# Experts' stage: gates spread four at a time, one bias matmul, gate arithmetic on GpSimd

**Profile.** How to read it: one execution, slowest core, us unless ns; L and a number is a source line. 1 busy time by engine, 2 the same in 40 slices (tenths; PEclk the granted TensorE clock), 3 DMA queues, 4 the chain that set the end, 5 groups by cost and what they waited for, 6 DMA issues and landing times. The chain is left out here.

```text
span 2127.0 us, 63103 instructions; the slowest of 8 cores (2104.2 to 2127.0 us)
## 1 busy us (share of the span) xinstructions
PE 1816.4 (85%) x27614; PEld 1181.8 (56%) x27614; DVE 1444.0 (68%) x2705; ACT 1039.8 (49%) x1615; POOL 858.7 (40%) x795
## 2 busy tenths in 40 slices
PE   6688888888888888778986989989999789999994
PEld 2344444444444444334466888878888466655662
DVE  2599999999999999947846444455555445444551
ACT  3799999999999999521121000060000234333440
POOL 0499999999999999910024000000022000000000
PEclk9899999999999999989987999999999989999996
DMA  2332223222222333030031020020000431222134
GB/s 71 88 73 70 71 71 71 71 74 71 76 71 73 79 74 75 21 113 1 0 106 41 4 68 4 4 48 4 4 4 4 91 131 40 60 82 57 47 68 98
DMA packets 88822, 121.04 MB, mean 57 GB/s; under 512 B 26305, under 2 KB 53185, under 8 KB 87362
## 3 DMA queue, kind: packets, MB, share of 16 engines
q1 hardware_dynamic: 68146, 87.37, 15.9%
q10 hardware_dynamic: 20400, 29.63, 5.0%
HBM read 96.00 MB, written 20.97 MB: 55 GB/s over the span
## 5 line engine op out<-in xcount | busy, mean ns | idle before, releaser
L874 POOL TENSOR_TENSOR mamba_h<-mamba_h,mamba_c_rep 128x512 f32<-128x512 f32 x512 | 639.5, 1277 | 11.8 <-POOL mamba_carry L865 2.7
L769 DVE TENSOR_TENSOR_SCAN mamba_h<-mamba_decay,mamba_carry,mamba_inject 128x512 f32<-128x512 f32 x512 | 619.6, 1263 | 24.4 <-ACT mamba_decay L673 23.8
L1365 PE MATMUL sweep_bank<-sweep_state,sweep_taps 128*128 128x64 bf16 x13500 | 457.4, 194 | 57.4 <-DVE sweep_state L1463 25.3
L1365 PEld LDWEIGHTS sweep_bank<-sweep_state,sweep_taps 128*128 128x128 bf16 x13500 | 426.2, 98 | 91.0 <-DVE sweep_state L1463 67.9
L486 PEld LDWEIGHTS mamba_inject<-sb_ident,mamba_prod 128*128 128x128 f32 x2048 | 242.5, 145 | 343.8 <-DVE mamba_h L769 228.2
L486 PE MATMUL mamba_inject<-sb_ident,mamba_prod 128*128 128x128 f32 x2048 | 326.2, 287 | 97.2 <-DVE mamba_h L769 84.3
L673 ACT ACTIVATE mamba_decay<-mamba_dt_rep,sb_a_log 128x512 f32<-128x512 f32 x512 | 350.4, 710 | 21.2 <-DMA mamba_dt_rep<-dt_kept 12.0
L1876 PE MATMUL spectral_product_bank<-spectral_x,sb_matrices 128*32 128x256 f32 x4096 | 264.2, 382 | 0.8 <-DVE spectral_x L2028 0.8
L663 ACT ACTIVATE mamba_prod<-mamba_dtu_t,mamba_b_t 128x256 f32<-128x256 f32 x512 | 234.7, 495 | 6.2 <-PE mamba_inject L486 5.7
L1463 DVE SCALAR_TENSOR_TENSOR sweep_state<-sweep_bank,wide 128x64 bf16<-128x64 f32 x250 | 60.1, 241 | 241.5 <-PE sweep_bank L1365 241.5
L1535 POOL TENSOR_TENSOR sweep_taps_rest<-sb_sweep,sweep_taps 128x1152 f32<-128x1152 f32 x4 | 9.5, 2372 | 376.3 <-ACT sweep_taps L1492 376.3
(11 more groups left out here) (256 smaller groups left out, 2271.2 us busy)
## 6 DMA issues: line engine op xcount, KB each, us to landing
mamba_dt_rep<-dt_kept SPq DMA_DIRECT2D x128, 256.0 KB, 6.4
mamba_c_rep<-c_kept ACTq DMA_DIRECT2D x64, 256.0 KB, 3.7
dt_kept<-mamba_dt SPq DMA_DIRECT2D x16, 512.0 KB, 3.2
sweep_table<-in_forward SPq DMA_DIRECT2D x2, 3072.0 KB, 14.9
fwd<-in_forward ACTq DMA_DIRECT2D x16, 384.0 KB, 4.5
spectral_inv<-in_backward SPq DMA_DIRECT2D x16, 384.0 KB, 4.0
sweep_raw<-in_m_all SPq DMA_DIRECT2D x4, 1024.0 KB, 12.7
uhat<-products SPq DMA_DIRECT2D x3, 1024.0 KB, 7.1
```

Source lines behind the costliest of these rows:

```text
L769: nc.vector.tensor_tensor_scan(h[:, state_at(U, n)], decay[:, (GROUPS * U + n) % DECAYS], inject[:, (GROUPS * U + n) % 3], carry[:, v, n:n ...
L874: nc.gpsimd.tensor_tensor(h[:, at], h[:, at], c_rep[:, U % 2, j], ALU.mult).then_inc(weighed, 1)
L1365: mm = nc.tensor.matmul(out, taps[:, k % 2, q, j], state[:, slot, part, j:j + SIDE], start=False, stop=(part == 2 and j == KERNEL - 1))
```

**Old kernel.**

| | us |
|---|---|
| median of 3 runs | 2145.42 |
| lowest, highest | 2122.28, 2212.7 |
| profiled execution, its own time | 2128.8 |
| its span on the slowest core (cores 2104.2 to 2127.0) | 2127.0 |
| first instruction of the experts' stage, first of the norm after it | 964.3, 1062.7 |
| busy over the span: PE, DVE, ACT, POOL | 1816.4, 1444.0, 1039.8, 858.7 |

**Reference program.**

```python
def _L0_ffn_ref(x, router_w, router_b, expert_w, expert_b):
    router_probs = softmax(x @ router_w + router_b, axis=-1)
    top_p, top_i = jax.lax.top_k(router_probs, 2)
    top_p = top_p / jnp.sum(top_p, axis=-1, keepdims=True)
    expert_out = jnp.einsum('bnd,edc->bnec', x, expert_w) + expert_b
    gathered = jnp.take_along_axis(expert_out, top_i[..., None], axis=2)
    return jnp.einsum('bnk,bnkc->bnc', top_p, gathered)
...
t = _to_tokens(x)                                   # (4, 4096, 128)
t = t + _L0_ffn_ref(_ln_t(t), router_w, router_b, expert_w, expert_b)
```

**Modification.**

- The gate parts of a token are written four times, once to each block of 32 columns, so that after the turn each group of 32 partitions holds all of them. Four experts' spreads are then issued one behind the other, each with a contraction over 32 rows of its own row group and a bank of its own.
- The bias's three bfloat16 parts lie in three row groups of one matrix, and one matmul replaces three.
- PE routes tile j+2 and DVE chooses its experts during tile j; before it was tile j+1. The turn comes after the second expert instead of after the fifth.
- Eight of DVE's small operations on a tile (weighting, adding and splitting the gates) are now GpSimd's, on the same shapes, with the three writes of the split four times as wide.
- The products have eight buffers instead of four, and the result is added to the residual at the start of the next tile.
- At the start of the stage the first router matmuls no longer wait for the bias's parts.

```diff
-        gated = s.sb("gated", [C, RING, NT])
-        bias_part = s.sb("bias_part", [C, 3, C], BF16)
+        gated = s.sb("gated", [C, EXPERTS, NT])
+        bias_part = s.sb("bias_part", [C, C], BF16)
+        bias_split = s.sb("bias_split", [C, 2, C], BF16)
...
             def turn(j):
-                pe.wait_ge(step, ROUTER * (j + 1))
+                if j >= TILES:
+                    return
+                pe.wait_ge(split_made, 5 * (j + 1))
+                if j:
+                    pe.wait_ge(gates_ready, j)
...
-            def spread(j, slot, e):
-                if e == 0:
-                    pe.wait_ge(gates_ready, j + 1)
-                g = EXPERTS * j + e
-                pe.wait_ge(gated_ready, g + 1)
-                nc.tensor.matmul(gate_bank[:, e % RING], w["pick"][:, e], gates_t[:, slot],
-                                 start=True, stop=True).then_inc(gate_spread, 1)
-
-            def expert(j, slot, e):
-                pe.wait_ge(gated_ready, EXPERTS * j + e + RING + 1)
-                nc.tensor.matmul(out_bank[:, slot], w["expert"][:, e], gated[:, e % RING],
+            def spread(j, first):
+                if j >= TILES:
+                    return
+                pe.wait_ge(gates_ready, j + 1)
+                if j or first:
+                    pe.wait_ge(gated_ready, EXPERTS * j + first)
+                for r in range(COPIES):
+                    rows = slice(32 * r, 32 * (r + 1))
+                    mm = nc.tensor.matmul(gate_bank[:, r], w["pick"][rows, first + r], gates_t[rows, j % 2],
+                                          start=True, stop=True)
+                mm.then_inc(gate_spread, 1)
+
+            def bias(j):
+                if j >= 2:
+                    pe.wait_ge(added, j - 1)
+                nc.tensor.matmul(out_bank[:, j % 2], bias_part[:], gates_t[:, j % 2],
+                                 start=True, stop=False, skip_group_check=True)
+
+            def expert(j, e):
+                pe.wait_ge(gated_ready, EXPERTS * j + e + 1)
+                nc.tensor.matmul(out_bank[:, j % 2], w["expert"][:, e], gated[:, e],
                                  start=False, stop=(e == EXPERTS - 1), skip_group_check=True).then_inc(mixed, 1)
 
-            def bias(j, slot):
-                pe.wait_ge(added, j + 1)
-                for part in range(3):
-                    nc.tensor.matmul(out_bank[:, slot], bias_part[:, part], gates_t[:, slot],
-                                          start=(part == 0), stop=False, skip_group_check=True)
-
-            pe.sem_inc(mixed, RING)
-            pe.sem_inc(turned, 1)
-            pe.wait_ge(set_up, 6)
-            route(0, 0)
+            route(0)
+            route(1)
+            pe.wait_ge(set_up, 8)
             turn(0)
-            spread(0, 0, 0)
-            spread(0, 0, 1)
-            for i in range(TILES // 2):
-                for slot in range(2):
-                    j = 2 * i + slot
-                    route(j + 1, 1 - slot)
-                    bias(j, slot)
-                    for e in range(EXPERTS):
-                        if e + 2 < EXPERTS:
-                            spread(j, slot, e + 2)
-                        else:
-                            spread(j + 1, 1 - slot, e + 2 - EXPERTS)
-                        expert(j, slot, e)
-                        if e == 4:
-                            turn(j + 1)
+            spread(0, 0)
+            for j in range(TILES):
+                route(j + 2)
+                bias(j)
+                spread(j, HALF)
+                for e in range(HALF):
+                    expert(j, e)
+                    if e == 1:
+                        turn(j + 1)
+                spread(j + 1, 0)
+                for e in range(HALF, EXPERTS):
+                    expert(j, e)
...
+            copy(0)
+            copy(1)
             ratios(0)
-            gate_rows(0, 0)
-            for i in range(TILES // 2):
-                for slot in range(2):
-                    j = 2 * i + slot
-                    act.wait_ge(routed, j + 1)
-                    copy(i + slot, 1 - slot)
-                    ratios(j + 1)
-                    gate_rows(j + 1, 1 - slot)
+            copy(2)
+            ratios(1)
+            gate_rows(0)
+            for j in range(TILES):
+                ratios(j + 2)
+                copy(j + 3)
+                gate_rows(j + 1)
...
-                if part == 3:
-                    dve.wait_ge(step, done + 16)
-                    for r in range(2):
-                        nc.vector.tensor_tensor(hot[:, r], hot[:, r], share[:, :, r:r + 1].to_broadcast(lanes),
-                                                ALU.mult).then_inc(step, 1)
-                    dve.wait_ge(step, done + 18)
-                    nc.vector.tensor_tensor(gates[:], hot[:, 0], hot[:, 1], ALU.add).then_inc(step, 1)
-                    dve.wait_ge(turned, j + 1)
-                    high, mid, low = (split[:, :, EXPERTS * p:EXPERTS * (p + 1)] for p in range(3))
-                    dve.wait_ge(step, done + 19)
-                    nc.vector.tensor_copy(high, gates[:]).then_inc(step, 1)
-                    dve.wait_ge(step, done + 20)
-                    nc.vector.tensor_tensor(rest[:, 0], gates[:], high, ALU.subtract).then_inc(step, 1)
-                    dve.wait_ge(step, done + 21)
-                    nc.vector.tensor_copy(mid, rest[:, 0]).then_inc(step, 1)
-                    dve.wait_ge(step, done + 22)
-                    nc.vector.tensor_tensor(rest[:, 1], rest[:, 0], mid, ALU.subtract).then_inc(step, 1)
-                    dve.wait_ge(step, done + 23)
-                    nc.vector.tensor_copy(low, rest[:, 1]).then_inc(step, 1)
...
+                if j:
+                    dve.wait_ge(gates_made, j)
+                dve.wait_ge(chosen, done + 10)
...
+            def gate(j, e):
+                if j >= TILES:
+                    return
+                dve.wait_ge(gate_spread, 2 * j + e // HALF + 1)
+                if j:
+                    dve.wait_ge(mixed, EXPERTS * (j - 1) + e + 1)
+                nc.vector.tensor_tensor(gated[:, e], xn[:, tile_cols(j)], gate_bank[:, e % HALF],
+                                        ALU.mult).then_inc(gated_ready, 1)
+
+            def add(j):
+                dve.wait_ge(mixed, EXPERTS * (j + 1))
+                tile = x[:, tile_cols(j)]
+                nc.vector.tensor_tensor(tile, tile, out_bank[:, j % 2], ALU.add).then_inc(added, 1)
...
+            choose(0)
+            weigh(0)
+            choose(1)
...
+            for p, rest_of in enumerate((w["bias"], bias_rest[:, 0], bias_rest[:, 1])):
+                rows = slice(32 * p, 32 * (p + 1))
+                nc.vector.tensor_copy(bias_part[rows], rest_of[rows]).then_inc(set_up, 1)
+            for e in range(HALF):
+                gate(0, e)
+                if e == 1:
+                    weigh(1)
+            for j in range(TILES):
+                if j:
+                    add(j - 1)
+                for e in range(HALF, EXPERTS):
+                    gate(j, e)
+                choose(j + 2)
+                for e in range(HALF):
+                    gate(j + 1, e)
+                    if e == 1:
+                        weigh(j + 2)
+            add(TILES - 1)
+        @block.gpsimd
+        def _(pool):
+            def make_gates(j):
+                lanes = [C, SUB, EXPERTS]
+                pool.wait_ge(chosen, CHOSEN * (j + 1))
+                if j:
+                    pool.wait_ge(split_made, 5 * j)
+                for r in range(2):
+                    nc.gpsimd.tensor_tensor(hot[:, r], hot[:, r], share[:, :, r:r + 1].to_broadcast(lanes),
+                                            ALU.mult).then_inc(hot_made, 1)
+                pool.wait_ge(hot_made, 2 * (j + 1))
+                nc.gpsimd.tensor_tensor(gates[:], hot[:, 0], hot[:, 1], ALU.add).then_inc(gates_made, 1)
+
+            def split_gates(j):
+                lanes = [C, SUB, COPIES, EXPERTS]
+                parts = split[:].rearrange("p k (r w) -> p k r w", r=COPIES)
+                high, mid, low = (parts[:, :, :, EXPERTS * p:EXPERTS * (p + 1)] for p in range(3))
+                done = 5 * j
+                if j:
+                    pool.wait_ge(turned, j)
+                pool.wait_ge(gates_made, j + 1)
+                nc.gpsimd.tensor_copy(high, gates[:].unsqueeze(2).to_broadcast(lanes)).then_inc(split_made, 1)
+                pool.wait_ge(split_made, done + 1)
+                nc.gpsimd.tensor_tensor(rest[:, 0], gates[:], high[:, :, 0], ALU.subtract).then_inc(split_made, 1)
+                pool.wait_ge(split_made, done + 2)
+                nc.gpsimd.tensor_copy(mid, rest[:, 0].unsqueeze(2).to_broadcast(lanes)).then_inc(split_made, 1)
+                pool.wait_ge(split_made, done + 3)
+                nc.gpsimd.tensor_tensor(rest[:, 1], rest[:, 0], mid[:, :, 0], ALU.subtract).then_inc(split_made, 1)
+                pool.wait_ge(split_made, done + 4)
```

(169 more changed lines are left out.)

**Predicted.** TensorE was taken to bound the experts' stage: a tile from 10.81 to about 8.6 us, 2.1 less in each of eight tiles, 17 us. About 16 us off a fast level mostly near 2130 gave 2117 us, range 2098 to 2143.

**Outcome.** New time over old: 0.9951, so close to no change.

| | before | after |
|---|---|---|
| median of 21 runs, us | 2129.87 | 2120.0 |
| lowest, us | 2122.28 | 2113.39 |
| profiled execution: its own time, span of its slowest core, us | 2128.8, 2127.0 | 2121.0, 2119.2 |
| the experts' stage, median of the eight cores of the profiled execution, us | 99.1 | 90.0 |

The ratio is 0.9951, with a 95% interval of 0.9931 to 0.9970: 0.5% faster, about 10 us. In these two executions it differs by 1.2 us at most between cores, where the whole span differs by 16 to 23, so the experiments are judged by it.

What follows compares the result with a forecast made beforehand.

Steps and rivals of the forecast that it cites:

- TensorE sets the pace, and four spreads run side by side: Experts' stage: TensorE busy 10.88 of 11.00 us; on four row groups eight spreads cost two, 1.3 us less a tile.
- GpSimd's chain is at most 3.9 us and fits: GpSimd's eight gate operations, at most 0.48 us each, take under 3.9 us; their loop about 8.3 us against 8.6.
- The way to slower that was feared: GpSimd's small strided operations with hand-overs take about 0.9 us each; loop 11.5 us against 10.8, time 2138 us.
- VectorE needs about 7.6 us a tile and stays below TensorE: Experts' stage: without its 1.6 us for weighting and splitting gates, VectorE needs about 7.6 us a tile, below TensorE.
- A tile takes 0.81 + 0.21 + 0.43 + 6.88 + 0.3, about 8.6 us: TensorE's tile: router 0.81, one bias matmul 0.21, spreads 0.43, experts 6.88, turn and idle 0.3; before, 10.81 us.
- what was to go (0.43, 1.3 and 0.2): Savings a tile: two bias matmuls 0.43 us, spreads side by side 1.3, idle around the turn 0.2.
- 2.1 us in each of eight tiles: Experts' stage: each of eight tiles takes 2.1 us less, 17 us in all.
- The longer first chain is given back by the router: First tile: GpSimd's unhidden chain costs about 2 us more than VectorE's, regained as the router skips waiting for bias parts.
- Without overlap of the row groups 1.3 us a tile comes back and 7 us is saved: Spreads in the experts' stage: if row groups do not overlap, 1.3 us a tile returns and about 7 us is saved.

**Why the prediction was right, and which of its terms were wrong.**

The main cause of the measured 0.5% is that TensorE, which paces the experts' stage, needs less time for the gates, 0.33 us for four spreads instead of 0.86, and that VectorE was relieved enough to let it. A tile of 512 tokens went from 10.81 to 9.91 us (start of a router block to the start of the next), and the stage from 99.1 to 90.0 (first copy of ScalarE to the first matmul of the next norm, median of the cores). Both parts are needed. With all four spreads put on one row group a group took 0.96 us instead of 0.33 and the stage 101.6. With GpSimd's eight operations put back on VectorE, in one piece between a tile's second and third product, the stage took 99.3: nothing of the gain was left.

The forecast was 2117 us, within 2%, about 16 us less, 17 of them in the stage; measured are 2120.0 us and about 10 less (6 to 15 by the interval), 9.1 in the stage. So the direction was right, and the gain was forecast 1.6 times too large for the kernel and 1.9 times for the stage. That the time itself came within 3 us is in part luck: 16 us off the 2129.87 of the kernel before would be 2114. Point by point:

- TensorE sets the pace, and four spreads run side by side. Right: four take 0.33 us where they took 0.86.
- GpSimd's chain is at most 3.9 us and fits. Right: it took 2.55 us, 0.24 to 0.29 us an operation. The way to slower that was feared, 0.9 us each, did not come.
- VectorE needs about 7.6 us a tile and stays below TensorE. Right: 8.53 of 11.00 us is 7.7 in 9.91. But how much it does on average was not the question. Put back on VectorE between a tile's second and third product, the eight operations made TensorE wait 1.02 us a tile.
- A tile takes 0.81 + 0.21 + 0.43 + 6.88 + 0.3, about 8.6 us. This is the step that failed: it took 9.91. Two terms were left out, and the sum was a little off from the start: the blocks of the kernel before add up to 10.09 of its 10.81 us, so that 0.72 us was left beside them and not 0.5, and what was to go (0.43, 1.3 and 0.2) is 1.9 and not 2.1. That 0.72 was the turn (0.23) and, around it, about 0.5 us of waits for VectorE and of weight loads that came late for them.
  - ScalarE's program has the next tile's gates behind the ratio of the tile after. With the copy of the gates put first, and nothing else, a tile took 9.21 us and the stage 87.0, so this wait was worth 0.70 us a tile. ScalarE was busy 1.2 of 11 us; it held TensorE up by its order alone. The forecast had no term for ScalarE at all.
  - A group of 32-row matmuls costs more than its slot. With 0.22 for a group of spreads and for the turn the blocks add up to 8.56 us, yet the tile without ScalarE's wait takes 9.21. The distances between starts show where 0.6 of these 0.65 lie: about 0.1 in the slot ahead of a group (the bias takes 0.31, not 0.21), 0.1 in the group (0.33, not 0.22) and 0.1 in the first expert matmul behind it (0.53, not 0.43), twice a tile. With the second group cut in two by the bias matmul, two more changes of rows, a tile went from 9.21 to 9.63: 0.42, of which the added slot is 0.22 and the changes 0.2. At each change the weight load starts with its matmul and not under the one before.
- So 2.1 us in each of eight tiles. On the slowest core, from 98.5 us to 90.1, only tiles 1 to 4 behave alike, and gave 0.9 each (3.6). The last three tiles gave 7.0, as they have one router block of 0.81 instead of three (one had been run ahead, and one was for a ninth tile that does not exist), and ScalarE holds them up little or not at all. The start with the first tile lost 2.2: 21.6 us to the second tile's router block before, 23.8 after. Together 8.4. In the median of the cores the start lost 1.5 (22.2 to 23.7), as the slowest core had the shortest stretch at 1.2 GHz before the change.
- The longer first chain is given back by the router. Wrong. GpSimd's first chain took 0.8 us more than VectorE's (2.5 against 1.7) and not 2, and the first router block started 1.0 us earlier, yet the first expert matmul came 13.4 us after the stage's start, before 12.2 (on most other cores 14.3 against 13.0). The turn waited for the bias's parts, now made by VectorE behind the choices of two tiles (0.6 us of the 1.2), and the products of the first tile came late. And the granted clock stayed at 1.2 GHz longer in this stretch: for 17.1 us on all eight cores, against 13.6 to 13.7 on seven and 10.2 on the slowest one before.
- Without overlap of the row groups 1.3 us a tile comes back and 7 us is saved. The 1.3 is right: with all spreads on one row group a tile took 1.27 us more. The 7 is not, as it stood on the tile of 8.6 us: the stage took 2.5 us more than before the change.

For the clock a reason was tested: the new idle of 1.8 us in the first tile. With it filled, the cores whose clock had fallen 1.6 to 1.7 us after the stage's start had it back at 15.3 us instead of 18.7; those on which it had fallen within 0.6 us of the start were at 1.2 GHz for 17.1 us, as without the filling. So the idle has a part in it on some cores, and what else keeps the clock low on the others is open. Filling the gap alone made the stage 1.0 us longer, since it moved VectorE's choice back and ScalarE waited for that. With ScalarE's order mended as well, the stage took 85.8 us.

The Trainium skill bears on two of these. Its page "TensorEngine Tiling (Array Packing)", under Key Properties, says that tiles work independently, and that changing the tiling mode drains the engine. The traces agree with both, at 0.33 us for four spreads on four groups against 0.96 on one, and some 0.1 us more wherever 32-row and 128-row matmuls meet. Its page "PSUM — Partial Sum Buffer", in the section "Engine vs sequencer instructions", has ScalarE's queue as strictly first in, first out; the trace shows that as the gates' copy that starts 2.16 us after the turn, behind the wait for the ratio.

**What to carry to other kernels.**

When a change lets one engine run further ahead, read every other engine's program in its new order: a ready transfer behind a wait for later work holds up the engine that sets the pace, and its own busy share doesn't show it. Row groups make short contractions run side by side, but count a fixed price for each change of rows (0.3 us a group here), and put more of them into one group, as four cost no more than two here. Multiply a gain by the tiles that really run in the steady state, and count the start and the end apart.

**What was not expected of the hardware.**

- Where matmuls over 128 rows and over 32 meet, about 0.1 us is lost at a granted clock of 1.00, whether the short ones are two or four, on one row group or on four: 0.32 and 0.33 us for a group on several, 0.96 for 4 x 0.216 on one. The next weight load starts there only with its own matmul. The kernel before paid the same 0.1 us (an expert matmul of 0.53 us instead of 0.43) with 128 rows throughout, where a weight load had waited for VectorE.
- GpSimd's 128x32 additions and products took 0.24 to 0.25 us and its 128x128 casts to bfloat16 0.29, well under the 0.48 us of a 128x64 addition elsewhere in the kernel; VectorE took 0.19 for a 128x32 one and 0.23 for the same cast. A chain of eight small operations lost 0.7 us by going to GpSimd (2.55 against 1.86 us that it added on VectorE), far less than it freed.
- At the start of the stage the granted clock stayed at 0.50 for 17.1 us after the change, on every core, against 13.6 to 13.7 us on seven cores before and 10.2 on the eighth. With the new idle filled it was 13.6 to 13.7 us on the five cores (of sixteen in two runs) whose clock had fallen 1.6 to 1.7 us after the stage's start, and 17.1 on the other eleven. The moment of the rise alone, on cores that fell at different times, compares nothing.
